# Self and cross attention of a transformer block run as one pipeline of 32 groups

### Which function is being tuned?

```python
def _attention(x, ctx, wq, wk, wv, wo, bo):      # 20 heads of 64
    q, k, v = split(x @ wq), split(ctx @ wk), split(ctx @ wv)
    sim = jnp.einsum('bhid,bhjd->bhij', q, k) * SCALE
    attn = jax.nn.softmax(sim, axis=-1)
    out = jnp.einsum('bhij,bhjd->bhid', attn, v)
    return merge(out) @ wo + bo

x = _L0_xattn_ref(x, ctx_2048, ...)   # 20 heads of 8; all 64 keys are the context
n = _layer_norm(x, ln1_g, ln1_b)
x = x + _attention(n, n, a1_wq, a1_wk, a1_wv, a1_wo, a1_bo)              # self
n = _layer_norm(x, ln2_g, ln2_b)
x = x + _attention(n, context, a2_wq, a2_wk, a2_wv, a2_wo, a2_bo)        # cross
x = _geglu_ff(_layer_norm(x, ln3_g, ln3_b), ff_w1, ff_b1, ff_w2, ff_b2) + x
```

### What does the change do?

- `attention` is called once instead of twice. One block holds 32 groups: 16 of self attention and 16 of cross attention. The tail of self group 15 stands beside the front of cross group 0. Tiles and semaphores are shared by the two; the parts of the context are kept where self attention's weights were; output weights and bias of cross attention are loaded over those of self attention while its first group runs.
- At the start of a group x goes into the banks `proj[0]` and `turned`, the context into `y` and `proj[1]`, all ahead of the score of the last quad of the group before. VectorE makes all the `lo` parts ahead of that quad's maximum. The wait of `times_values` for the context's parts is gone; `project_keys` waits for them.
- The layer norm works in place, without the tile `hat`; a load of x now waits for the affine part of the norm.
- In ip attention the identity and the context are loaded first, and each user waits for what it needs, not for all first loads; the stage's own four weight pieces have four stage tiles in place of two. The 24 pieces of self attention's weights are split one to each step of groups 1 to 5, in place of two to each step of groups 0, 1 and 15.

```diff
-def over_groups(engine, body):
-
-    body(0, True, False, True)
-    body(1, True, True, True)
-    with engine.Fori(2, GROUPS - 1) as g:
+def over_groups(engine, body, unrolled=2):
+
+    for g in range(unrolled):
+        body(g, True, g > 0, True)
+    with engine.Fori(unrolled, GROUPS - 1) as g:
         body(g, True, True, True)
     body(GROUPS - 1, True, True, False)
     body(GROUPS, False, True, False)
...
     TIMES = [(0, s) for s in range(4, UNITS)] + [(g, s) for g in (1, GROUPS - 1) for s in range(UNITS)]
...
-    def __init__(self, nc, ctx, tag, loads, jobs):
-        self.loads, self.jobs, self.first = loads, jobs, loads.jobs
-        self.stage = [ctx.enter_context(nc.sbuf_tensor(f"{tag}_stage{i}", [P, PIECE], F32)) for i in range(2)]
+    def __init__(self, nc, ctx, tag, loads, jobs, depth=2, times=TIMES, side="left"):
+        self.loads, self.jobs, self.first, self.depth, self.times = loads, jobs, loads.jobs, depth, times
+        self.stage = [ctx.enter_context(nc.sbuf_tensor(f"{tag}_stage{i}", [P, PIECE], F32, side=side))
+                      for i in range(depth)]
...
-            if n >= 2:
-                act.wait_ge(self.loads.split, self.first + n - 1)
-            act.dma_start(self.stage[n % 2][:, 0:source.shape[1]], source).then_inc(self.loads.staged[n % 2], 16)
+            if n >= self.depth:
+                act.wait_ge(self.loads.split, self.first + n - self.depth + 1)
+            act.dma_start(self.stage[n % self.depth][:, 0:source.shape[1]], source)\
+               .then_inc(self.loads.staged[n % self.depth], 16)
...
+            for first in range(self.depth - 1):
+                self.load(act, first)
+        self.load(act, n + self.depth - 1)
         source, hi, lo = self.jobs[n]
...
 
+def over_stages(engine, body):
+
+
+    for stage in range(2):
+        first = stage * GROUPS
+        for m in range(2):
+            body(first + m, stage, m, True, first + m > 0)
+        with engine.Fori(first + 2, first + GROUPS - 1) as g:
+            body(g, stage, None, True, True)
+        body(first + GROUPS - 1, stage, GROUPS - 1, True, True)
+    body(2 * GROUPS, 1, GROUPS, False, True)
+
+
...
         sp.wait_ge(self.stored, 16 * (g + 1))
         if real(g - 1):
-            sp.wait_ge(self.hatted, TILES * g)
+            sp.wait_ge(self.ready, 2 * g)
         sp.dma_start(self.x[:], x_in[n]).then_inc(self.arrived, 16)
...
-            if real(g - 1):
-                dve.wait_ge(self.ready, 2 * g)
-        dve.tensor_scalar(self.hat[:, t, :], self.x[:, t, :], self.mv[:, t, 0:1], self.rstd[:, t:t + 1],
+        dve.tensor_scalar(self.x[:, t, :], self.x[:, t, :], self.mv[:, t, 0:1], self.rstd[:, t:t + 1],
...
+        pool.tensor_tensor(self.x[:], self.x[:], gain[:].unsqueeze(1).broadcast_to([P, TILES, DIM]),
                            ALU.mult).then_inc(self.gained, 1)
         pool.wait_ge(self.gained, g + 1)
...
+        c_x = sb("c_x", [P, TILES, CTX])
+        self_ctx.close()
...
+        splitters.append(Splitter(nc, ff_ctx, "ff", loads, ff_w.jobs, side="right"))
+        c_hi, c_lo = (ff_ctx.enter_context(nc.sbuf_tensor(f"att_c_{part}", [P, 2, GROUP], F32R, side="right"))
+                      for part in ("hi", "lo"))
+
...
+        ctx_in = ctx_dram.rearrange("(g t p) c -> g p t c", t=TILES, p=P)
+        c_arrived = sem("c_arrived")
+        c_turned = sem("c_turned")
+        c_rounded = sem("c_rounded")
+        c_split = sem("c_split")
+        c_bank = [sm.y[:], sm.proj[1][:]]
+        x_bank = [sm.proj[0], sm.turned]
 
 
...
-                if isinstance(g, int) and g == 0:
-                    if cross:
-                        load_ctx(0)
+            def load_ctx(n):
+                if real(n - 1):
+                    sp.wait_ge(c_turned, 2 * n)
+                sp.dma_start(c_x[:], ctx_in[n]).then_inc(c_arrived, 16)
+
+            def body(g, stage, m, front, tail):
+                n = g - stage * GROUPS
+                if m == 0 and stage == 0:
                     loads.plain_loads(sp, plain)
-                if ahead:
-                    ln.load(sp, x_in, g + 1, g + 1)
-                    if cross:
-                        load_ctx(g + 1)
-                if isinstance(g, int) and g == GROUPS - 1:
-                    ln.load(sp, x_out, GROUPS, 0)
+                    load_ctx(0)
+                if m == 1 and stage == 1:
+                    sp.wait_ge(ln.resid, 2 * GROUPS)
+                    sp.wait_ge(ln.multiplied, TILES * 2 * GROUPS)
+                    loads.plain_loads(sp, plain_last)
+                if front and m != GROUPS - 1:
+                    ln.load(sp, x_of[stage], g + 1, n + 1)
+                    if stage:
+                        load_ctx(n + 1)
+                if m == GROUPS - 1:
+                    ln.load(sp, x_of[stage + 1], g + 1, 0)
+                if m == 0 and stage == 1:
+                    sp.wait_ge(v_in, GROUPS * UNITS)
+                    sp.wait_ge(ln.ready, 2 * GROUPS)
+                    loads.plain_loads(sp, plain_late)
                 if tail:
-                    ln.store(sp, x_out, g - 1)
+                    done = stage if m != 0 else stage - 1
+                    ln.store(sp, x_of[done + 1], g - 1, g - 1 - done * GROUPS)
                 if front:
-                    ln.load_again(sp, x_in, g)
-
...
                     if s == 0 and front:
-                        ln.rest_lo(dve, sm.proj, g, 0)
+                        for part in range(2):
+                            ln.rest_lo(dve, x_bank, g, part)
                     if s == 6 and tail:
                         ln.add(dve, sm.y, g - 1, 1)
                         ln.add(dve, sm.y, g - 1, 2)
+                    if s == 0 and front and stage:
+                        for c in range(2):
+                            dve.wait_ge(c_rounded, 2 * (g - GROUPS) + c + 1)
+                            dve.tensor_tensor(c_lo[:, c, :], c_bank[c], c_hi[:, c, :].bitcast(F32),
+                                              ALU.subtract).then_inc(c_split, 1)
                     if not late and one:
                         sm.maximum(dve, *before(g, x, 1))
-                    if s == 0 and front:
-                        ln.rest_lo(dve, sm.proj, g, 1)
-                    if not late and one:
                         sm.shift(dve, *before(g, x, 1))
-                    if s == 0 and front and cross:
-                        for c in range(2):
-                            dve.wait_ge(c_rounded, 2 * g + c + 1)
-                            dve.tensor_tensor(c_lo[:, c, :], c_bank[c], c_hi[:, c, :].bitcast(F32),
-                                              ALU.subtract).then_inc(c_split, 1)
                     if late and one:
...
             def project_keys(g, u):
                 cols, bank = slice(u * P, (u + 1) * P), sm.proj[(u + 1) % 2]
-                if u == 0:
-                    if cross:
-                        pe.wait_ge(c_split, 2 * g + 2)
-                else:
+                k_hi, k_lo, k_rem = weights[g // GROUPS][1]
+                if g + u > 0:
                     pe.wait_ge(v_in, g * UNITS + u)
-                if cross:
+                if g >= GROUPS and u == 0:
+                    pe.wait_ge(c_split, 2 * (g - GROUPS) + 2)
+                if g >= GROUPS:
                     parts = [(k_hi[:, c, cols], c_hi[:, c, :]) for c in range(2)] \
                         + [(k_lo[:, c, cols], c_hi[:, c, :]) for c in range(2)] \
...
                 if g * QUADS + w > 0:
                     pe.wait_ge(o_in, 2 * (g * QUADS + w))
-                if cross and w == 2:
-                    pe.wait_ge(c_split, 2 * min(g + 2, GROUPS))
...
                         pe.wait_ge(k_in, g * UNITS)
                     else:
-                        pe.wait_ge(v_in, g * UNITS)
-                ln.transpose(pe, identity, sm.proj, g, part)
+                        pe.wait_ge(sm.copied, 2 * (g * QUADS - 2))
+                ln.transpose(pe, identity, x_bank, g, part)
 
             def turn_context(g, c):
-                pe.wait_ge(c_arrived, 16 * (g + 1))
+                pe.wait_ge(c_arrived, 16 * (g - GROUPS + 1))
                 if c == 0:
                     pe.wait_ge(ln.added, TILES * (g + ln.done - 1))
-                elif g > 0:
-                    pe.wait_ge(o_in, 2 * (g * QUADS - 3))
+                else:
+                    pe.wait_ge(v_in, g * UNITS)
                 for t in range(TILES):
-                    last = pe.transpose(c_bank[c][:, t * P:(t + 1) * P], c_x[:, t, c * P:(c + 1) * P], identity[:])
-                last.then_inc(c_turned, 1)
-
-            def body(g, front, tail, ahead):
+                    end = pe.transpose(c_bank[c][:, t * P:(t + 1) * P], c_x[:, t, c * P:(c + 1) * P], identity[:])
+                end.then_inc(c_turned, 1)
+
+            for g in range(last + 1):
+                front, tail = g < last, g > 0
+                if g == GROUPS:
+                    pe.wait_ge(loads.split, cross_split)
```

(120 more changed lines are left out.)

109 lines of the change are left out of this document (46 added, 63 removed).

### What does the profiler show before the change?

One profiled execution on the slowest core, in us unless ns is written; L12 is line 12 of the kernel. 1 busy time (PEld: TensorE's weight loads), 2 busy tenths in 40 slices (PEclk: granted clock), 3 DMA queues, 4 the chain that ended last, 5 costly groups with the idle time before them and its releaser, 6 DMA issues. The chain is left out here.

```text
span 2849.9 us, 91820 instructions
## 1 busy us (share of the span) xinstructions
PE 2701.5 (95%) x39168; PEld 2268.0 (80%) x39168; DVE 1405.0 (49%) x2289; ACT 1484.7 (52%) x2638; POOL 824.8 (29%) x584
## 2 busy tenths in 40 slices
PE   6899999899999999999979999999999999999999
PEld 4677777678888888888867888888888888877888
DVE  4777878554444444444525333433333433334554
ACT  4565766456555655565535445555555545542222
POOL 2343444222223222222212222222222222223443
PEclk8899999899999999999999999999999999999999
DMA  2211121210000000000111000001000010001211
GB/s 77 65 45 55 56 61 52 62 43 16 16 17 29 16 16 21 25 16 16 37 55 32 23 23 23 23 28 32 23 23 23 23 30 23 16 11 48 70 56 51
DMA packets 132908, 97.95 MB, mean 34 GB/s; under 512 B 5088, under 2 KB 132576, under 8 KB 132576
## 3 DMA queue, kind: packets, MB, share of 16 engines
q1 hardware_dynamic: 123936, 82.97, 10.2%
q10 hardware_dynamic: 8640, 9.70, 1.2%
HBM read 71.69 MB, written 20.97 MB: 33 GB/s over the span
## 5 line engine op out<-in xcount | busy, mean ns | idle before, releaser
L272 POOL TENSOR_TENSOR cross_sm_e<-cross_sm_e,cross_sm_inverse 128x1024 f32<-128x1024 f32 x80 | 152.5, 1906 | 850.4 <-DVE cross_sm_inverse L255 850.4
L272 POOL TENSOR_TENSOR self_sm_e<-self_sm_e,self_sm_inverse 128x1024 f32<-128x1024 f32 x80 | 152.6, 1907 | 658.7 <-DVE self_sm_inverse L255 658.7
L248 DVE TENSOR_REDUCE cross_sm_total<-cross_sm_e 128x16 f32<-128x1024 f32 x80 | 97.6, 1220 | 271.5 <-ACT cross_sm_e L259 271.4
L591 ACT ACTIVATE cross_outs<-cross_sm_out 128x512 f32<-128x512 f32 x160 | 88.8, 596 | 201.6 <-PE cross_sm_out L745 177.2
L757 PE MATMUL self_sm_y<-self_wo,self_outs 128*128 128x160 f32 x1280 | 186.4, 301 | 4.2 <-DVE ln_xo L453 3.5
L757 PE MATMUL cross_sm_y<-cross_wo,cross_outs 128*128 128x160 f32 x1280 | 186.5, 301 | 2.2 <-DVE ln_xo L453 1.5
L757 PEld LDWEIGHTS self_sm_y<-self_wo,self_outs 128*128 128x128 f32 x1280 | 180.6, 191 | 9.6 <-issue 4.9
L757 PEld LDWEIGHTS cross_sm_y<-cross_wo,cross_outs 128*128 128x128 f32 x1280 | 181.0, 191 | 7.0 <-issue 2.2
L231 DVE TENSOR_REDUCE cross_sm_top<-cross_sm_scores 128x16 f32<-128x1024 f32 x80 | 97.8, 1223 | 177.6 <-PE cross_sm_scores L724 177.5
L248 DVE TENSOR_REDUCE self_sm_total<-self_sm_e 128x16 f32<-128x1024 f32 x80 | 97.5, 1219 | 167.4 <-ACT self_sm_e L259 167.4
L591 ACT ACTIVATE self_outs<-self_sm_out 128x512 f32<-128x512 f32 x160 | 88.8, 596 | 172.5 <-PE self_sm_out L745 148.8
(11 more groups left out here) (202 smaller groups left out, 7346.1 us busy)
## 6 DMA issues: line engine op xcount, KB each, us to landing
x<-ln_xo SPq DMA_DIRECT2D x48, 320.0 KB, 2.5
ln_x<-x SPq DMA_DIRECT2D x48, 320.0 KB, 3.5
ln_xr<-x SPq DMA_DIRECT2D x48, 320.0 KB, 3.2
ip_c_x<-in_ctx SPq DMA_DIRECT2D x16, 512.0 KB, 5.8
cross_c_x<-in_ctx SPq DMA_DIRECT2D x16, 512.0 KB, 4.0
ip_x<-in_x SPq DMA_DIRECT2D x16, 320.0 KB, 4.3
ln_xr<-in_x SPq DMA_DIRECT2D x16, 320.0 KB, 3.8
out<-ln_xo SPq DMA_DIRECT2D x16, 320.0 KB, 2.4
```

Source lines behind the costliest of these rows:

```text
L248: dve.tensor_reduce(self.total[:], self.e[w % 3][:], axis=AX.X, op=ALU.add).then_inc(self.summed, 1)
L272: pool.tensor_tensor(e, e, self.inverse[:].rearrange("p r q -> p (r q)").unsqueeze(2).broadcast_to([P, 16, 64]), ALU.mult).then_inc(self.n ...
L591: act.activation(outs[:, 2 * w + z, :].rearrange("p (k b i) -> p k b i", k=4, b=2), sm.out[:, :, z * 256:(z + 1) * 256].rearrange("p b (k ...
```

### What were the times without the change?

| | |
|---|---|
| median of 3 runs | 2844.88 us (2841.98 to 2848.4) |
| the profiled execution, its own time | 2851.72 us |
| its span | 2849.9 us |
| mean granted TensorE clock | 0.979 |
| busy: TensorE matmul (PE) | 2701.5 us, 95% |
| busy: TensorE weight load (PEld) | 2268.0 us, 80% |
| busy: ScalarE (ACT) | 1484.7 us, 52% |
| busy: VectorE (DVE) | 1405.0 us, 49% |
| busy: GpSimd (POOL) | 824.8 us, 29% |
| DMA | 97.95 MB moved, mean 34 GB/s |

### What happened to the run time?

Faster: a run takes 3.2% less time than it did.

The changed kernel takes 2755.1 us (median of 4 runs, 2749.3 to 2758.79) against 2845.86 us (4 runs) before: ratio 0.968, 95% interval 0.9659 to 0.9702, or 91 us less. The spans of the profiled executions are 2755.2 and 2849.9 us. The forecast was 2783 us with a range of 2764 to 2808: faster, as said, but by half as much again, and outside the range.

A forecast was written before the change was run, and what follows sets the result against it. TensorE was taken to bound the kernel, busy for 2701.5 of 2849.9 us. Gains of 35, 18, 4 and 5 us sum to 62; some 5 us lost and 5 won beside them leave 2783 us, 8 times in 10 between 2764 and 2808.

The forecast's parts named there:

- four mechanisms: Gains claimed: 35 us at group starts, 18 between self and cross attention, 4 at the kernel's start, 5 in ip attention.
- boundary of self and cross attention: Between the two stages TensorE drains, waits for block and context load, and refills; removing this was counted at 18 us.
- clock: Beside the four counted gains, some 5 us more from a higher TensorE clock and shorter first cross groups.
- weight splits: In ip attention, moving splits out of groups 0, 1 and 15 helps, costs some in groups 2 to 5: 5 us net.
- waits at group starts: TensorE's waits for context lo parts (29.2 us, cross attention) and x's second part (7.9 us, self attention) go: 35 us.
- first loads: At kernel start TensorE waits until 10.2 us; identity and context first, with four weight stages, wins 4 us.
- What would come back: Some 5 us of the 62 us sum return as short new waits at group starts.
- way to the other side: Work ahead of the maximum delays the last quad's softmax, 2.2 us at each of 31 group starts: 2853 us; slower 0.03.

### Why was the prediction wrong?

The kernel became 91 us faster (2845.9 to 2755.1 us, ratio 0.968) where 62 us were counted and 2783 us said. The main cause: TensorE bounds the kernel and now pauses for 84.6 us in place of 148.4, and because it pauses less often it keeps its higher clock, so the same 39168 matmuls are busy for 2670.6 us in place of 2701.5. In the traces two thirds of the gain are pauses and one third is clock. The direction and three of the four mechanisms were right; two terms of the sum failed. Beside the boundary of self and cross attention, clock was counted at 5 us, and the traces show 23 of the 31 us there; the weight splits were counted at 5 us, and moving them alone brought 22, about half of it clock. The 31 us are one trace against one: in five traces with the same form of the first stage its busy time differs by up to 9 us, so a part of that size is not certain.

1. **The waits at group starts, counted as their length.** The prediction took the 29.2 us and 7.9 us of waits from the trace and called them 35 us. With only VectorE's order at group starts changed the kernel was 36 us faster although a third of the waits remained; with the old banks, and TensorE's old order at group starts, put back into the changed kernel it was 13 us slower. Together that is 49 us, and 49.6 us is what self and cross attention without their boundary lost in the traces: 37 us of idle time, near the 35 counted, and 12.6 us of busy time. The failed step: a wait was priced at its own length. In cross attention 15 of 16 groups had a pause of 1.94 us (once 2.04), and behind it the granted clock fell from 1.00 (2.4 GHz) to 0.50 (1.2 GHz) in about every third group: 64 matmuls took 1.89 us there and 1.16 us in the others, and such a group 69.3 us and not 67.8. With the pause brought back into the changed kernel by one change of order (1.78 us in most groups), 14 groups of cross attention took 34.2 us more, 25.5 us idle and 8.7 us of busy time. The Trainium skill, TensorE: Matmul & The Clock Gate, section "HAM oscillation — how this bites in real kernels", describes waits for DMA inside a loop that throttle TensorE, so that each tile of the loop starts at the lower clock. The trace agrees that a repeated wait in a loop is followed by the lower clock; it differs in that the waits are for VectorE and 1.94 us long, and that the clock fell in 6 of 15 groups and not in each.

2. **The weight splits in ip attention, counted at 5 us net.** This was the term most off. With one piece a step in groups 1 to 5 in place of two a step in groups 0, 1 and 15, and nothing else of the change, the kernel was 22 us faster, and with all changes of that stage 23 us, where start and splits were counted as 9. The prediction looked at VectorE's share of busy time (35.6 of 50 us) and not at what stood still behind the splits: in groups 1 and 2 ScalarE waited at weight pieces for loads and splits for 24.5 us, its copies for the softmax came late, and TensorE waited for these for 11.6 us. The two groups took 79.1 us before, at a clock of 0.85, and 56.3 us with the pieces moved, at 1.00; the stretch from group 15 on went from 65.0 to 56.9 us, and groups 3 to 7 from 146.4 to 156.1. Whether the number of pieces in a step, their groups, or VectorE's place for them inside a step, which moved too, did the most is not shown. Groups 0 to 2 and the last group were the place to look at, by their clock: the trace of before has 0.83 to 0.86 there.

3. **The boundary of self and cross attention, counted at 18 us.** It brought 22: the last self and the first cross group take 124.8 us in place of 146.8, with idle time down from 16.4 to 2.3 us and the clock from 0.95 to 1.00. In two blocks, with the first stage and VectorE's order as changed, the stretch stayed at 147 us; in one block with the old banks it took 125.8 us. Here the clock had been part of the sum, and the term came out well.

4. **The first loads, counted at 4 us.** TensorE starts 4.4 us earlier in the trace. In the five kernels with the changed loads the first stage ends at 497.3 to 502.6 us, and with the splits moved but the old loads at 507.7 us, in a trace that is 5 us slower than that kernel's median. By the times the two kernels differ by 3 us (2826.54 and 2829.75), within their intervals: whether the early start reaches the end isn't shown.

5. **What would come back.** The prediction set 5 us of new waits at group starts against 5 us of clock. The new waits are small: idle time in 14 groups of cross attention is 1.1 us, and the wait for x's lo parts, 4.3 us in 4 places, was 2.0 us before. The clock brought 23 us beside the boundary: 12.6 in self and cross attention, 10.5 in ip attention. What did come back is elsewhere: feed-forward became 2.6 us longer (269.0 to 271.6 us). VectorE there waits 5.3 us in 4 places for the load of x, which with the in-place norm starts later, after the affine part. This loss is in every trace with the in-place norm and in none without; that no run changed the norm alone leaves it argued and not shown.

The way to the other side, a softmax delayed by the lo parts at each group start until the time reached 2853 us, did not happen: in 14 groups of cross attention VectorE is busy for 383 of 922.6 us and TensorE idle for 1.1. TensorE had the scores, the query projection and the values product to do meanwhile. (The price named for it, 2.2 us at each of 31 group starts, is 68 us, which gives 2851 us and not 2853.)

The parts add up to the whole: order 36, ip attention 23, joined block 22, banks 13, less 2.6 in the feed-forward, is 91 us. That it meets to 1 us is luck: the 36, 23 and 13 us are each uncertain by 6 to 10 us, and the 22 and 2.6 are read from traces. No run left out the joined block alone.

### What carries over to other kernels?

Where TensorE bounds a kernel and the granted clock is below 1.00, price a repeated pause by its length and by the slower matmuls behind it: compare in the trace the same matmuls in groups with and without a dip of the clock, and put both terms into the sum. Look at the stretches with the lowest clock first, and ask which engine, working in order, stands at a wait in front of what TensorE needs. Side work such as splitting weights for a later stage can hold up an engine that TensorE needs, if a piece waits for the buffer of one before: here two pieces a step cost 22 us more than one piece a step in other groups.

### What did the runs show of the hardware?

- Pauses of 1.94 us at the start of a group lowered the clock in about every third group and not in the others, pauses of 1.78 us in five of the 13 groups that had them, though the pauses were equal to 0.01 us. Why in these groups and not in the others stays open. A pause of 0.6 us in each group lowered it in none (14 groups: busy 921.67 us at 1.00, as with no pause, 921.46 us).
- Each such dip cost 1.5 us (groups of 69.3 against 67.8 us). In stretches of 4 us that begin near the end of a pause of 1.78 us the granted clock was 0.59 in one group and 1.00 in another.
